# A context stored transposed, split into two fp16 halves from SBUF a tile ahead, in a fused retention and expert kernel

## The diff under test

The context lies transposed in memory (the host lays it out), so that each load of a tile brings the contraction index on the partitions. TensorE transposes only x. The head of the step splits 256 columns instead of 512. The context is split by a ScalarE copy and a VectorE subtraction of their own, from SBUF to a buffer of two slots, for the tile one step ahead of the one in projection; they stand after the gate activation on ScalarE and ahead of the first mask on VectorE. The key and value products read that buffer, and the reload of the context's buffer waits for that subtraction instead of the transposes.

```diff
-            xcs = s1("xcs", [P, 2, 2 * KC, P], F16)
+            xcs = s1("xcs", [P, 2, KC, P], F16)
+            cxs = s1("cxs", [P, 2, 2, KC, P], F16)
...
-                        wait(sp, t1, t.at(1, -1))
-                        sp.dma_start(ctxb[:, t.slot(2), :], ctx_v[bass.ds(t.at(1), 1)].rearrange("o p d -> p (o d)")
+                        wait(sp, cx_lo, t.at(1, -1))
+                        sp.dma_start(ctxb[:, t.slot(2), :], ctx_d[bass.ds(t.at(1), 1)].rearrange("o p d -> p (o d)")
...
-                        nc.scalar.activation(xcs[:, 0], bT[:, :, :], ACT.Copy).then_inc(xc_hi, 1)
+                        nc.scalar.activation(xcs[:, 0], bT[:, 0:KC, :], ACT.Copy).then_inc(xc_hi, 1)
...
+                    t = tile_of(XN)
+                    if t is not None:
+                        act.wait_ge(ctx_in[t.slot(2)], t.per(2, 16, 16))
+                        wait(act, proj_vg, t.at(1, -1))
+                        nc.scalar.activation(cxs[:, t.slot(2), 0], ctxb[:, t.slot(2), :].rearrange("p (k n) -> p k n", k=KC),
+                                             ACT.Copy).then_inc(cx_hi, 1)
...
-                        vec.tensor_tensor(xcs[:, 1], bT[:, :, :], xcs[:, 0], ALU.subtract).then_inc(xc_lo, 1)
+                        vec.tensor_tensor(xcs[:, 1], bT[:, 0:KC, :], xcs[:, 0], ALU.subtract).then_inc(xc_lo, 1)
...
+                    t = tile_of(XN)
+                    if t is not None:
+                        dve.wait_ge(cx_hi, t.at(1, 1))
+                        vec.tensor_tensor(cxs[:, t.slot(2), 1], ctxb[:, t.slot(2), :].rearrange("p (k n) -> p k n", k=KC),
+                                          cxs[:, t.slot(2), 0], ALU.subtract).then_inc(cx_lo, 1)
                     c = tile_of(SCORE)
                     if c is not None:
                         mask_round(c, 0)
...
                         pe.wait_ge(xn_done, t.at(1, 1))
-                        pe.wait_ge(ctx_in[t.slot(2)], t.per(2, 16, 16))
...
                         for k in range(KC):
-                            nc.tensor.transpose(bT[:, k, :], xn[:, t.slot(2), P * k:P * k + P], const("ident"))
-                        for k in range(KC):
-                            z = nc.tensor.transpose(bT[:, KC + k, :], ctxb[:, t.slot(2), P * k:P * k + P],
-                                                    const("ident"))
+                            z = nc.tensor.transpose(bT[:, k, :], xn[:, t.slot(2), P * k:P * k + P], const("ident"))
                         z.then_inc(t1, 1)
...
-                        three(bQK[:, D:2 * D], [(xcs[:, 0, KC + k], xcs[:, 1, KC + k], *wa("qkvg", k, D, 2 * D))
+                        pe.wait_ge(cx_lo, t.at(1, 1))
+                        three(bQK[:, D:2 * D], [(cxs[:, t.slot(2), 0, k], cxs[:, t.slot(2), 1, k], *wa("qkvg", k, D, 2 * D))
...
-                        three(bVG[:, 0:D], [(xcs[:, 0, KC + k], xcs[:, 1, KC + k], *wa("qkvg", k, 2 * D, 3 * D))
+                        three(bVG[:, 0:D], [(cxs[:, t.slot(2), 0, k], cxs[:, t.slot(2), 1, k], *wa("qkvg", k, 2 * D, 3 * D))
```

More of the change, by code:

```diff
@@ L137, in build @@
     x_v = x_d.rearrange("b (c p) d -> (b c) p d", p=P)
-    ctx_v = ctx_d.rearrange("b (c p) d -> (b c) p d", p=P)
     by_expert = nc.dram_tensor("rows_by_expert", [NL * CAP + SPARE * P, DW], F32).ap()
@@ L259, in build @@
             xc_hi, xc_lo = sem("xc_hi"), sem("xc_lo")
+            cx_hi, cx_lo = sem("cx_hi"), sem("cx_lo")
             proj_qk, proj_vg = sem("proj_qk"), sem("proj_vg")
@@ L1492 @@
     pad.view(np.int32)[:, TK] = T * P + np.arange(PADS * P)
-    arrays = dict(x=x, ctx=ctx_1024, wa=wa, bias=bias, gains=gains, wf=wf, c32=c32, c16=c16, pad=pad)
+    ctx_t = np.asarray(ctx_1024).reshape(T, P, KC, P).transpose(0, 3, 2, 1).reshape(T, P, D)
+    arrays = dict(x=x, ctx=ctx_t, wa=wa, bias=bias, gains=gains, wf=wf, c32=c32, c16=c16, pad=pad)
     arrays = {f"{k}_in": np.ascontiguousarray(np.asarray(v)) for k, v in arrays.items()}
```

## What the kernel has to compute

```python
def _L0_xattn_ref(query, key, value, W_Q, W_K, W_V, g_w, g_b, out_w, out_b):
    q = jnp.einsum('bld,hde->bhle', query, W_Q)
    k = jnp.einsum('bld,hde->bhle', key, W_K)
    v = jnp.einsum('bld,hde->bhle', value, W_V)
    q = _xpos(q, downscale=False)
    k = _xpos(k, downscale=True)
    sim = jnp.einsum('bhnd,bhsd->bhns', q, k) * _decay_mask(L, H)[None]
    ret = jnp.einsum('bhns,bhsd->bhnd', sim, v)
    ...  # normalised per head
    gate = jax.nn.silu(query @ g_w.T + g_b)
    return ret * gate @ out_w.T + out_b

x = x + jnp.tanh(g_xattn[0]) * _L0_xattn_ref(_layernorm(x, axis=-1), ctx_1024, ctx_1024, ...)
x = x + jnp.tanh(g_ffn[0]) * _L0_ffn_ref(_layernorm(x, axis=-1), ...)  # shared expert and 2 of 8 experts
```

## The kernel as it stood

| What | Value |
|---|---|
| time, median of 3 | 700.27 us |
| the profiled execution: its own time, its span | 701.2 us, 699.4 us |
| mean granted TensorE clock | 0.98 |
| busy over the span: PE, DVE, ACT, POOL | 633.4, 439.7, 392.0, 431.8 us |
| busy in the 80 us from 120 to 200: PE, DVE, ACT, POOL | 77.00, 69.40, 40.06, 73.50 us |
| context load (128 KB), issue to landing, median | 2.1 us |
| ScalarE copy of the bank (512 columns), mean from 120 to 280 | 597 ns |
| VectorE subtraction of it (512 columns), the same | 680 ns |

### Its profile

How to read it: one execution, slowest core, us unless ns; L and a number is a source line. 1 busy time by engine, 2 the same in 40 slices (tenths; PEclk the granted TensorE clock), 3 DMA queues, 4 the chain that set the end, 5 groups by cost and what they waited for, 6 DMA issues and landing times. The chain is left out here.

```text
span 699.4 us, 21887 instructions
## 1 busy us (share of the span) xinstructions
PE 633.4 (91%) x6905; PEld 505.2 (72%) x6906; DVE 439.7 (63%) x1581; ACT 392.0 (56%) x970; POOL 431.8 (62%) x367
## 2 busy tenths in 40 slices
PE   1788999999999999997995789999999999999994
PEld 1667877777777777875884679777777777777773
DVE  5567888888888888986674556544444444444441
ACT  4556655544455445553442456566767676767672
POOL 4578899999999999998752000035455545545554
PEclk9999999999999999998999789999999999999998
DMA  7252211111111111000011794368887888888875
GB/s 259 61 168 62 62 55 55 54 53 61 56 49 55 51 60 55 28 34 31 33 47 37 251 294 130 93 118 134 132 134 128 129 132 131 128 129 130 132 114 68
DMA packets 88462, 68.79 MB, mean 98 GB/s; under 512 B 48562, under 2 KB 80946, under 8 KB 87860
## 3 DMA queue, kind: packets, MB, share of 16 engines
q1 hardware_dynamic: 74100, 49.36, 27.2%
q0 software_dynamic: 14304, 18.69, 17.2%
HBM read 34.91 MB, written 26.83 MB: 88 GB/s over the span
## 5 line engine op out<-in xcount | busy, mean ns | idle before, releaser
L1204 POOL DMA_INDIRECT out<-yb,xg x78 | 121.6, 1559 | 196.4 <-ACT yb L1252 192.1
L1461 PE MATMUL yD<-WFH,hs 128*128 (+1 forms) x784 | 145.1, 274 | 1.5 <-DVE hs L1331 1.0
L418 POOL TENSOR_TENSOR pout<-pin,pexp 128x2 f32<-128x2 f32 x78 | 123.9, 1599 | 24.5 <-DVE pin L747 23.8
L1461 PE MATMUL yD<-WFL,hs 128*128 (+1 forms) x392 | 107.2, 273 | 0.0
L1429 PE MATMUL uA<-WFH,xgs 128*128 x312 | 105.5, 379 | 1.1 <-DVE WFL L1350 1.1
L1461 PEld LDWEIGHTS yD<-WFH,hs 128*128 128x128 f16 x784 | 77.0, 98 | 10.2 <-issue 2.0
L467 POOL DMA_INDIRECT rows_by_expert<-xn,posi x64 | 65.3, 1021 | 22.3 <-issue 14.1
L1319 DVE TENSOR_TENSOR hk<-g,hk 128x256 f16<-128x256 f32 x78 | 33.1, 424 | 66.6 <-ACT hk L1219 66.6
L1331 DVE TENSOR_TENSOR hs<-hT,hs 128x256 f16<-128x256 f32 x78 | 33.1, 425 | 66.5 <-ACT hs L1240 65.6
L1233 ACT ACTIVATE g<-uA 128x512 f32<-128x512 f32 x78 | 46.7, 598 | 39.2 <-PE uA L1429 39.2
L655 DVE TENSOR_TENSOR sim<-bSS,c 128x512 f32<-128x512 f32 x64 | 44.2, 691 | 24.3 <-PE bR L985 20.7
(11 more groups left out here) (188 smaller groups left out, 1796.2 us busy)
## 6 DMA issues: line engine op xcount, KB each, us to landing
xg<-rows_by_expert SPq DMA_DIRECT2D x78, 129.0 KB, 2.4
stage<-wf_in SPq DMA_DIRECT2D x36, 256.0 KB, 3.5
X<-x_in SPq DMA_DIRECT2D x32, 128.0 KB, 2.2
ctxb<-ctx_in SPq DMA_DIRECT2D x32, 128.0 KB, 2.1
out<-X SPq DMA_DIRECT2D x32, 128.0 KB, 2.3
rows_by_expert<-pad_in SPq DMA_DIRECT2D x16, 129.0 KB, 2.9
rows_by_expert<-pad_in SPq DMA_DIRECT2D x1, 1806.0 KB, 8.9
hs<-hk SPq DMA_TRANSPOSE x78, 3.6
```

Of the source, the lines that this page charges most:

```text
L418: nc.gpsimd.tensor_tensor(pout[:, m.slot(2), a:b], pin[:, m.slot(2), a:b], pexp[:, a:b], ALU.pow).then_inc(done, 1)
L1204: pool.indirect_dma_start(out_d[:, :], bass.IndirectOffsetOnAxis(ap=xg[:, j % RX, TK:TK + 1].bitcast(I32), axis=0), yb[:, j % RY, :], None ...
L1461: z = mm(yD[p.slot(2)][:, :], st, mo, start=k == 0 and q_ == 0, stop=k == FC - 1 and q_ == 2)
```

## Measured

The edit saved 0.71% of the run time.

The kernel after took 694.68 us (median of 6 runs, 694.45 to 698.04), the kernel before 700.21 us (median of 6, 699.42 to 700.84). The ratio is 0.9929, with a 95% interval of 0.9910 to 0.9949: faster by 0.7%, about 5.5 us.

The account below looks back on a forecast made before the run. Steady steps were taken as bound by a TensorE-VectorE ring, with GpSimd's 9.49 us list just behind. About 16 steps at 0.18 us (2.9 us) plus about 0.5 us from filling steps gave 3.4 us: 696.9 us, range 693.5 to 700.6.

Parts of the forecast that it names:

- the sum: Whole kernel: 2.9 us from steady steps plus about 0.5 us from filling steps, total 3.4 us, giving 696.9 us.
- The main cause: TensorE's queue, steady step: two context transposes a tile removed, 0.22 us; net of 0.04 us, the step falls to 9.53.
- the ring: Steady step: TensorE's transposes, output, query and key products, scores and retention, with VectorE's masks between; shares the limit with GpSimd.
- The limit behind it: Steady step: GpSimd's same list every tile takes 9.49 us, so at most 0.22 us a step can be won.
- The cost of the added subtraction: VectorE before the mask: some 0.42 us almost fits 0.43 us of idle time; 0.04 us a step sticks out.
- The 16 steady steps: About 16 steps not limited by GpSimd before the change: 0.18 us won in each, 2.9 us in all.
- The shorter copies at the head: Head of the step: ScalarE's and VectorE's copies halve; no size given.
- The filling steps: Some three or four filling steps where GpSimd still waits: 0.1 to 0.2 us each, about 0.5 us.
- The expert stage: The stage behind the steps: does not change.
- The way to the other side: VectorE's subtraction waits for ScalarE or slows GpSimd's power operation: 0.3 us more in 20 steps, about 702.7 us; slower 0.13.

## Afterwards

### Why the prediction was right, and where it was short

The prediction was 696.9 us, with a range of 693.5 to 700.6, and faster by over 0.2% at 0.68. The kernel took 694.68 us: inside the range, on the side that was forecast, but with a gain of 5.5 us where 3.4 us were forecast. The path and the limit were foreseen; part of the size came from what the sum did not hold.

**The main cause.** The two transposes of the context that left TensorE's queue, 0.22 us a tile, shortened the ring (the loop of work that each hands to the other) through TensorE and VectorE that set the steady step, until GpSimd's list became the limit. The step fell from 9.71 to 9.49 us. With the two transposes put back alone it was 9.63 us, and 3.14 of the 5.23 us of lead that the change had gained by the end of the steady steps were gone. So they account for 0.14 of the 0.22 us a step; with one semaphore wait put back beside them it was 9.66 us, and the last 0.05 us are open.

**The limit behind it: right.** The prediction read from the gapless steps of the kernel before that GpSimd can't go below 9.49 us a step. The kernel after runs at 9.49 for the whole steady part, and with 0.54 us a step taken off GpSimd alone (its mask over two heads instead of four, 734 ns instead of 1276) it ran at 9.35, while the same relief left the kernel before at 9.70.

**The cost of the added subtraction: too high.** It was put at 0.04 us a step, and so the step at 9.53. It took 0.42 us, as taken from the nearest shape, and fitted into VectorE's idle time wholly: the mask behind it starts 0.97 us behind the start of the ranking product, TensorE's short product before it, in both kernels. The 16 steady steps brought 3.58 us where 2.9 were forecast.

**The terms of the ring: one was missed.** The prediction took only the transposes out of the ring. The change also takes one of four semaphore waits away from in front of TensorE's first transpose of a step. Put back where GpSimd doesn't hide it, that wait cost 0.08 us a step (9.43 against 9.35), although what it waits for had landed long ago. Free of GpSimd the change was worth 0.35 us a step: 0.22 for the transposes, 0.08 for the wait, and 0.05 that no run explains. In the kernel as it stands this hardly shows, since GpSimd caps the gain at 0.22. The Trainium skill's page "Perfetto Trace Analysis", section "Identifying Dependency Chains", says that instructions which wait for several engines may have extra semaphore instructions put in ahead of them; that fits a cost that appears although nothing is waited for, but the profile doesn't list such instructions, and no run here counts them.

**The shorter copies at the head: rightly left out.** The prediction named them and gave them no price. With both made 512 columns wide again the step stayed at 9.49, and with the transposes back too it stayed at 9.63. In the filling steps they were worth 0.2 us in the one case (141.67 against 141.47 us) and 0.4 in the other (143.08 against 142.67).

**The filling steps: too low.** The steps of the first tiles, up to 143 us, were put at 0.5 us, and brought 1.65 us (they end at 141.47 against 143.12 us). The saving comes with the first tiles, where GpSimd still waits for the others, and 1.59 us of it are there by 55 us. With the transposes put back alone 1.20 of the 1.65 us were gone.

**The clock: not in the sum.** In the profile of before TensorE's granted clock was 0.83 from 320 to 340 us, in that of after 1.00, and the draining steps, those behind the steady ones, were 2.47 us shorter. They took 58.3 us in each of the four profiles at 2.4 GHz with GpSimd's full mask, two of them with the transposes back, and 60.5 to 63.3 us in the four in which the clock fell from 320 to 340 us. The expert stage took 1.0 us more after than before, which is no more than it varies by in itself. The prediction's sum took everything behind the steady steps as unchanged. A second profile of the kernel before had the fall again, longer, at 704.38 us. So a part of the 5.5 us lies in this, and it isn't part of the mechanism that was argued: that it added to the gain was luck. How large a part is open, since the runs without a profile show only a mean clock. Whether the change makes the fall rarer, or how, stays open too: the changed kernel and its variants had it in two of seven profiles, there or just ahead, the kernel before, relieved of part of GpSimd's work or not, in three of three.

**The way to the other side** was that the subtraction, with both operands in SBUF, would be held up or would slow GpSimd. It did neither: it ran in 420 ns on average, and GpSimd's first operation kept its 3.6 us.

### What to carry to other kernels

When two engines' lists are nearly of the same length, read both before pricing a saving: the step falls only to the length of the second, here from 9.71 to 9.49 us, although 0.35 us had been freed. Put added work where an engine stands idle anyway, just ahead of the wait that ends late; 0.42 us of subtraction cost nothing there. And count the waits in front of an instruction that is reached late: one that is long satisfied still cost 0.08 us a step where GpSimd did not limit the step, and 0.03 us near its limit.

### What was not expected of the hardware

GpSimd's list limits the step after the change, and yet no wait for it stands among the waits of the other engines. A coupling that the waits don't show is seen in the timeline of the kernel after, here of GpSimd:

```profile
195.13 0.73 POOL L459 TENSOR_TENSOR WFH<-QKC,swp 128x256 f32<-128x256 f32 x1
```

and of VectorE (there the one-column subtraction of the router, which took 142 ns on average before):

```profile
195.44 0.44 DVE L724 TENSOR_TENSOR xn<-m 128x1 f32<-128x1 f32 x1
```

The small subtraction ends at 195.88 us, just when GpSimd's addition ends (195.86); its mean from 150 to 285 us rose from 142 to 282 ns, and it stands ahead of the router's result, for which TensorE waits. With GpSimd's mask made shorter, or with the transposes put back, it took 142 ns again. So it is long only in the kernels that run at GpSimd's 9.49 us. By contrast, the new subtraction was not held up beside GpSimd's scatter. GpSimd:

```profile
206.87 0.97 POOL L468 DMA_INDIRECT rows_by_expert<-xn,posi  x1 [0.30 <-issue]
```

VectorE, with the new subtraction:

```profile
207.00 0.42 DVE L770 TENSOR_TENSOR cxs<-ctxb,cxs 128x256 f16<-128x256 f32 x1
```

It took its plain 0.42 us within the scatter. The Trainium skill's page "SBUF — State Buffer", section "Who interferes with whom", states that a VectorE instruction with two SBUF inputs contends with a GpSimd instruction that reads SBUF, through a read interface that they share, and that it infers a two-input operation not to hold up the writing of descriptors; both pairs of rows agree. That this is the way in which GpSimd holds the ring at 9.49 us is argued from these rows and from the 142 ns of the relieved kernel; no run took the overlap away and left GpSimd's list as it is.
